# Capping the row gathers of the edge scores at four in flight

## The chip, the cores and the metric

The kernel runs on one core of one Trainium2 chip. The time is the device time of one execution in microseconds (us). A number given as "time before" is the median of three runs of the kernel before; rows of the trace come from one further execution that was profiled.

## What is computed

A graph of 12,500 nodes (256 numbers each) and 200,000 edges goes through two message-passing layers. The edges come sorted by `dst`. The change touches the first layer alone, and of it the scores. Cut to what matters:

```python
enh = node_features + 0.1 * query_emb[None, :]
Q = (enh @ Wq + bq).reshape(N, H, D)          # H = 4 heads of D = 64
K = (enh @ Wk + bk).reshape(N, H, D)
V = (enh @ Wv + bv).reshape(N, H, D)
mod_k = K[src] + 0.2 * rel_w[edge_relations][:, None, :]
scores = jnp.einsum('ehd,ehd->eh', Q[dst], mod_k) / D ** 0.5
...                                            # softmax of scores over each dst
agg = jax.ops.segment_sum(w[:, :, None] * V[src], dst, num_segments=N)
```

After it come the output projection, two layer norms, and a second layer that gathers rows by the other index, weighs them by a sigmoid and sums them.

## The kernel before

The program is a chain of stages with a barrier between them: `project` (Q, K and V of all nodes), `build_steps` (the order of the edges), `edge_scores`, `softmax_numerators`, `aggregate`, then the second layer's `build_steps`, `update_nodes`, `attend` and `finish`. The edges lie in tiles of P = 128, and U = 4 tiles are a group; there are G = 416 groups, so 1,664 tiles. All loops are written out in full in `edge_scores`, the stage of the change.

In that stage every engine goes through the groups g = 0, 1, 2, ... in order:

- **POOL** (line 696) issues four gathers for each group, one for each tile k = 0 to 3. A gather is an indirect DMA that fetches 128 rows of `kv_rows` (K and V of one node side by side, 512 float32, 2 KB a row, so 256 KB a gather) into `rows[g % KV_RING][:, k, :]`. The ring has KV_RING = 5 groups. From the sixth group on POOL first waits for `scored` (line 693: VectorE has finished the group that held the buffers) and for `v_stored` (line 694: the V half of those buffers is back in HBM). All four gathers of a group add to one semaphore, `rows_in[g % 5]`.
- **SP** issues the load of `spread` three groups ahead (line 663; the ids of a group's edges, broadcast over the partitions, 96 KB), then waits for the whole of `rows_in` (line 678), and stores the V half of the group's rows to `v_edges` (line 679, 512 KB in pieces of 1 KB) for the stage `aggregate`.
- **ScalarE** makes one-hot matrices of the ids (lines 709 and 713, `apart` and `hot`), **TensorE** picks the relation rows and Q rows by them (lines 808 and 810), and **VectorE** waits for both TensorE and `rows_in` (lines 784 and 785), adds, multiplies and reduces (lines 786, 789, 791), and puts one step of a merge sort for the second layer behind each group (lines 748, 751, 769, 771).

So POOL is free to run ahead of the rest by the five groups of the ring: nothing but lines 693 and 694 holds it back. The wait and the gathers read:

```python
for g in range(G):
    if g >= KV_RING:
        pool.wait_ge(scored, g - KV_RING + 1)
        pool.wait_ge(v_stored[g % KV_RING], 16 * (g // KV_RING))
    for k in range(U):
        pool.indirect_dma_start(out=rows[g % KV_RING][:, k, :], ...).then_inc(rows_in[g % KV_RING], 16)
```

Of the kernel before, what the change touches and what calls it, by code (L numbers as in the profile page):

```python
# [22 lines left out]
U = 4  # L23
# [8 lines left out]
KV_RING = 5  # L32
SPREAD = 4
PAIRS = U // 2
# [584 lines left out]
def edge_scores(nc, t, rel_w):  # L619


    with ExitStack() as ctx:
# [6 lines left out]
        def sem(name):  # L629
            t["spent"].append(ctx.enter_context(nc.semaphore(name)))  # L630
            return t["spent"][-1]
# [8 lines left out]
        ps_q = [pb(f"ps_q{u}", [P, U, D]) for u in range(2)]  # L640
        ps_rel = [pb(f"ps_rel{u}", [P, U, DH]) for u in range(2)]
        weights_in, rel_ready, rel_zeroed = sem("rel_in_sem"), sem("rel_ready"), sem("rel_zeroed")
        rows_in, rows_used = [nc.alloc_semaphore(name=f"s_rows_in{u}") for u in range(KV_RING)], sem("s_rows_used")
        minus_ready, apart_ready, hot_ready = (sem(f"s_{n}") for n in ("minus_ready", "apart_ready", "hot_ready"))
        v_stored, spread_in = [sem(f"s_v_stored{u}") for u in range(KV_RING)], [sem(f"s_spread_in{u}") for u in range(SPREAD)]
        picked, picked_used, scored = sem("s_picked"), sem("s_picked_used"), sem("s_scored")
# [7 lines left out]
        @block.sync  # L654
        def _(sp):
            sp.wait_ge(rel_zeroed, 1)
            for half in range(2):
                sp.dma_start(rel_in[half * R:(half + 1) * R, half, :], rel_w).then_inc(weights_in, 16)

            def spread(g):  # L660
                if g >= SPREAD:
                    sp.wait_ge(apart_ready, g - SPREAD + 1)
                sp.dma_start(spreads[g % SPREAD][:, :, :].rearrange("p n e -> p (n e)"),
                             t["what_rows"][g, :, :, :].rearrange("h n e -> h (n e)").unsqueeze(1).broadcast_to([2, R, IDS * P]))\
                    .then_inc(spread_in[g % SPREAD], 16)

            for g in range(SPREAD - 1):
                spread(g)
            for g in range(G):
                if g + SPREAD - 1 < G:  # L670
                    spread(g + SPREAD - 1)
                if g == MERGED_AT + 4:
                    sp.wait_ge(merged, 1)
                    sp.dma_start(t["sorted_keys"].rearrange("(p f) -> p f", f=F), keys[MERGED_IN][:, :]).then_inc(keys_out, 16)
                if g == MERGED_AT + 24:
                    sp.wait_ge(keys_out, 16)
                    sp.dma_start(t["local0"], t["local0_in"]).then_inc(local_in, 16)
                sp.wait_ge(rows_in[g % KV_RING], 16 * U * (g // KV_RING + 1))
                sp.dma_start(t["v_edges"][g * U * P:(g + 1) * U * P, :].rearrange("(k p) d -> p k d", p=P),
                             rows[g % KV_RING][:, :, D:2 * D]).then_inc(v_stored[g % KV_RING], 16)  # L680
            for u in range(KV_RING):
                sp.wait_ge(v_stored[u], 16 * len(range(u, G, KV_RING)))
            sp.wait_ge(local_in, 16)

        @block.gpsimd
        def _(pool):
            nc.gpsimd.memset(rel_in[:, :, :], 0.0).then_inc(rel_zeroed, 1)
            nc.gpsimd.iota(minus_p[:, :], [[1, 1]], base=-1, channel_multiplier=-1,
                           allow_small_or_imprecise_dtypes=True).then_inc(minus_ready, 1)

            for g in range(G):
                if g >= KV_RING:
                    pool.wait_ge(scored, g - KV_RING + 1)
                    pool.wait_ge(v_stored[g % KV_RING], 16 * (g // KV_RING))
                for k in range(U):
                    pool.indirect_dma_start(out=rows[g % KV_RING][:, k, :], out_offset=None, in_=t["kv_rows"],  # L696
                                            in_offset=bass.IndirectOffsetOnAxis(ap=t["other0"][:, g * U + k:g * U + k + 1], axis=0))\
                        .then_inc(rows_in[g % KV_RING], 16)

        @block.scalar  # L700
        def _(act):
# [19 lines left out]
        @block.vector  # L721
        def _(dve):
            def halves(now, distance, first, end):
                return (z[:, first:end].rearrange("p (n two d) -> p n two d", two=2, d=distance) for z in (pair[now], pair[1 - now]))

            def merge():


                flips, done, now = 0, 0, MERGES[0][1]
                for k in range(FREE + 1, LOGN + 1):  # L730
                    for q in range(4):
                        v = pair[now][:, q * F // 4:(q + 1) * F // 4]
                        if done:
                            dve.wait_ge(exchanged, done)
                        dve.tensor_scalar(v, v, two_signs[:, k - FREE - 1:k - FREE], None, ALU.mult).then_inc(to_flip, 1)
                        yield
                    yield
                    yield
                    now = 0
                    for j in range(k - FREE - 1, -1, -1):  # L740
                        parts = 4 if j in (0, k - FREE - 1) else 1
                        for q in range(parts):
                            if j == k - FREE - 1:
                                dve.wait_ge(flip_copied, 4 * flips + q + 1)
                            else:
                                dve.wait_ge(exchanged, done)
                            a, b = halves(now, 1 << j, q * F // parts, (q + 1) * F // parts)
                            dve.tensor_tensor(b[:, :, 0, :], a[:, :, 0, :], a[:, :, 1, :], ALU.min)
                            if parts == 1:
                                yield  # L750
                            last = dve.tensor_tensor(b[:, :, 1, :], a[:, :, 0, :], a[:, :, 1, :], ALU.max)
                            if j == 0:
                                last.then_inc(to_flip, 1)
                            elif q == parts - 1:
                                last.then_inc(exchanged, 1)
                            yield
                        if j:
                            done += 1
                        now = 1 - now
                    flips += 2  # L760
                    for _ in range(4):
                        yield
                    dve.wait_ge(flip_copied, 4 * flips)
                    now = 0
                    for j in range(FREE - 1, -1, -1):
                        if j < FREE - 1:
                            dve.wait_ge(exchanged, done)
                        a, b = halves(now, 1 << j, 0, F)
                        dve.tensor_tensor(b[:, :, 0, :], a[:, :, 0, :], a[:, :, 1, :], ALU.min)
                        yield  # L770
                        dve.tensor_tensor(b[:, :, 1, :], a[:, :, 0, :], a[:, :, 1, :], ALU.max).then_inc(exchanged, 1)
                        done += 1
                        now = 1 - now
                        yield
                assert now == MERGED_IN
                dve.wait_ge(exchanged, done)
                dve.sem_inc(merged, 1)
                yield

            merging = merge()  # L780
            for g in range(G):
                key = rows[g % KV_RING][:, :, 0:D]
                by_head = key.rearrange("p k (h d) -> p k h d", h=H)
                dve.wait_ge(picked, g + 1)
                dve.wait_ge(rows_in[g % KV_RING], 16 * U * (g // KV_RING + 1))
                dve.tensor_tensor(by_head, by_head, ps_rel[g % 2][:, :, :].unsqueeze(2).broadcast_to([P, U, H, DH]), ALU.add)\  # L786
                    .then_inc(rows_used, 1)
                dve.wait_ge(rows_used, g + 1)
                dve.tensor_tensor(key, key, ps_q[g % 2][:, :, :], ALU.mult).then_inc(picked_used, 1)  # L789
                dve.wait_ge(picked_used, g + 1)  # L790
                dve.tensor_reduce(t["score"][:, g * U * H:(g + 1) * U * H].rearrange("p (k h) -> p k h", h=H), by_head, AX.X, ALU.add)\  # L791
                    .then_inc(scored, 1)
                if 1 <= g <= MERGED_AT:
                    next(merging)
            dve.wait_ge(scored, G)
# [892 lines left out]
```

## Time and profile before

| | us |
|---|---|
| Time before, median of 3 runs (lowest, highest) | 6402.79 (6401.99, 6404.04) |
| The profiled execution's own time | 6404.14 |
| Its span, first to last instruction | 6402.3 |
| The stage of the scores in it, first gather to last score | 348 to 2861 |

The page of the profile gives the span 68% TensorE, 69% VectorE, 39% ScalarE and 66% POOL busy. These are averages over stages with different limits. A row of the groups of instructions reads: line, engine, operation, what is written and read, how often; then busy time, mean time of one, and the idle time of the engine just before them with what ended most of it. In the timeline each row has its start, its duration, and in brackets the idle time before it and what ended that. For DMAs the profile tells the time from the start of the issuing instruction to the landing of the last part.

### The profile page before, as it was taken

The page shows a single profiled execution, that of the slowest core. Times are in us where ns is not written, and L with a number is a line of the kernel's source. Part 1 is how long each engine was busy: PE and PEld are TensorE (multiplying, and loading weights), DVE is VectorE, ACT ScalarE, POOL GpSimd, SP SyncE. Part 2 cuts the span into 40 slices and gives each one's busy share as a digit, 9 for nine tenths or more (in the row PEclk, how much of TensorE's full clock was granted, in tenths as well). Part 3 has the DMA queues.
Part 4 walks back from the last instruction along what each step waited for, and adds up shares of the span by engine and source line. Part 5 has one row for each costly group of instructions (what it writes and reads, how often), then busy time and mean ns, then how long its engine had stood idle before and what let it go on. Part 6 is the DMA issues. An engine that isn't in the chain of part 4 may idle for free. (4 is left out here: it accounts for less than half of the span.)

```text
span 6402.3 us, 68406 instructions
## 1 busy us (share of the span) xinstructions
PE 4368.6 (68%) x14703; PEld 2952.3 (46%) x14703; DVE 4413.6 (69%) x9217; ACT 2510.2 (39%) x5966; POOL 4213.6 (66%) x4007
## 2 busy tenths in 40 slices
PE   9856666566566655664999997996666666666663
PEld 5544444444444444442666664443343333334341
DVE  8857777777777756668888887994555555555557
ACT  2133333333333323334888884772222222222223
POOL 0056667676666766643988884556777777777773
PEclk9977777777777777766999998997777777777776
DMA  4478888888888888872887883335666666666664
GB/s 147 126 232 281 279 277 278 280 280 279 278 278 280 283 275 281 278 233 86 247 248 245 248 247 103 102 94 159 162 162 161 162 162 162 162 162 163 162 162 141
DMA packets 863738, 1336.69 MB, mean 209 GB/s; under 512 B 88283, under 2 KB 640467, under 8 KB 863017
## 3 DMA queue, kind: packets, MB, share of 16 engines
q0 software_dynamic: 208288, 644.62, 35.2%
q1 hardware_dynamic: 588137, 572.24, 28.1%
q10 hardware_dynamic: 66914, 115.46, 6.1%
q8 instruction: 135, 2.21, 0.2%
q14 instruction: 264, 2.16, 0.1%
HBM read 1059.09 MB, written 272.90 MB: 208 GB/s over the span
## 5 line engine op out<-in xcount | busy, mean ns | idle before, releaser
L696 POOL DMA_INDIRECT s_rows<-kv_rows,other x1664 | 1685.2, 1013 | 812.4 <-issue 469.8
L1485 POOL DMA_INDIRECT t_rows<-xj_rows,other x1564 | 1491.6, 954 | 492.5 <-issue 476.1
L1587 PE MATMUL ps_xsum<-t_rows,t_att 128*128 x3328 | 1266.4, 536 | 705.6 <-DVE t_att L1540 705.6
L1587 PEld LDWEIGHTS ps_xsum<-t_rows,t_att 128*128 128x128 f32 x3328 | 774.0, 259 | 1198.3 <-issue 904.3
L1540 DVE SCALAR_TENSOR_TENSOR t_att<-iota,local,t_att 128x128 f32<-128x128 f32 x1664 | 577.2, 347 | 946.9 <-ACT t_att L1519 944.5
L810 PE MATMUL ps_q<-node_tab,hot 128*128 x3328 | 1174.4, 517 | 0.0
L1519 ACT ACTIVATE t_att<-t_att,t_rows 128x128 f32<-128x128 f32 x1664 | 531.2, 389 | 1425.0 <-SPq L1472 1412.8
L808 PE MATMUL ps_rel<-rel,hot 128*128 128x128 f32 x1664 | 386.8, 371 | 1007.7 <-ACT hot L713 931.0
L709 ACT ACTIVATE apart<-spread,minus_p 128x768 bf16<-128x768 uint8 x416 | 388.8, 935 | 1684.2 <-DMA spread<-what_rows 1684.2
L786 DVE TENSOR_TENSOR s_rows<-s_rows,ps_rel 128x1024 f32<-128x1024 f32 x416 | 507.3, 1219 | 727.2 <-PE ps_q L810 726.4
L810 PEld LDWEIGHTS ps_q<-node_tab,hot 128*128 128x128 f32 x3328 | 862.5, 272 | 156.4
L1135 PE MATMUL ps_sum<-a_terms,a_hot 128*128 128x260 f32 x3328 | 830.1, 392 | 71.6 <-DVE node_tab L1116 47.5
L808 PEld LDWEIGHTS ps_rel<-rel,hot 128*128 128x128 f32 x1664 | 299.0, 254 | 1198.9 <-issue 833.2
L1060 POOL TENSOR_TENSOR a_terms<-a_terms,score 128x1024 f32<-128x1024 f32 x416 | 781.7, 1902 | 103.7 <-DMA a_terms<-v_edges 89.4
L1116 DVE TENSOR_TENSOR node_tab<-node_tab,ps_sum 128x260 f32 x1664 | 705.2, 424 | 154.8 <-PE ps_sum L1135 53.0
L1135 PEld LDWEIGHTS ps_sum<-a_terms,a_hot 128*128 128x128 f32 x3328 | 600.0, 190 | 301.7 <-issue 214.5
L1554 DVE TENSOR_TENSOR node_tab<-node_tab,ps_xsum 128x256 f32 x1664 | 688.0, 413 | 2.1 <-DVE node_tab L1554 0.6
L789 DVE TENSOR_TENSOR s_rows<-s_rows,ps_q 128x1024 f32<-128x1024 f32 x416 | 507.8, 1221 | 14.2
L791 DVE TENSOR_REDUCE score<-s_rows 128x16 f32<-128x1024 f32 x416 | 507.5, 1220 | 14.2
L1069 ACT ACTIVATE a_far<-iota,keys 128x128 bf16<-128x128 f32 x1456 | 469.3, 389 | 4.7 <-PEq L829 4.7
L713 ACT ACTIVATE hot<-apart,ones 128x768 f32<-128x768 bf16 x416 | 388.9, 935 | 13.5
L1082 ACT ACTIVATE a_hot<-a_far,ones 128x512 f32<-128x512 bf16 (+1 forms) x416 | 278.1, 668 | 140.7 <-PE ps_sum L1135 134.4
(225 smaller groups left out, 3628.7 us busy)
## 6 DMA issues: line engine op xcount, KB each, us to landing
v_edges<-s_rows SPq DMA_DIRECT2D x416, 512.0 KB, 13.4
a_terms<-v_edges SPq DMA_DIRECT2D x416, 512.0 KB, 4.3
t_att<-a_rows ACTq DMA_DIRECT2D x416, 256.0 KB, 3.6
spread<-what_rows SPq DMA_DIRECT2D x416, 96.0 KB
s_rows<-kv_rows,other POOLq DMA_INDIRECT x1664, 5.3
t_rows<-xj_rows,other POOLq DMA_INDIRECT x1564, 3.3
kv_rows<-kv_out SPq DMA_DIRECT2D x97, 256.0 KB, 2.0
xj_rows<-n_hx SPq DMA_DIRECT2D x97, 130.0 KB, 2.4
```

Of the source, the lines that this page charges most:

```text
L696: pool.indirect_dma_start(out=rows[g % KV_RING][:, k, :], out_offset=None, in_=t["kv_rows"], in_offset=bass.IndirectOffsetOnAxis(ap=t["oth ...
L789: dve.tensor_tensor(key, key, ps_q[g % 2][:, :, :], ALU.mult).then_inc(picked_used, 1)
L808: nc.tensor.matmul(ps_rel[g % 2][:, 2 * j:2 * j + 2, :], hot[g % 2][:, U + j, :], rel_02[:, :, :], start=True, stop=True)
L810: last = nc.tensor.matmul(ps_q[g % 2][:, k, :], hot[g % 2][:, k, :], q[k], start=True, stop=True)
L1060: nc.gpsimd.tensor_tensor(by_head, by_head, weight.unsqueeze(3).broadcast_to([P, U, H, DH]), ALU.mult).then_inc(weighed, 1)
L1116: dve.tensor_tensor(acc, acc, ps_sum[g % 2][:, k, 0:AW], ALU.add).then_inc(added, 1)
L1135: last = nc.tensor.matmul(ps_sum[g % 2][:, k, 0:AW], hot[g % 4][:, k, :], terms[g % DEEP][:, k, :], start=True, stop=True)
L1485: pool.indirect_dma_start(out=rows[:, at:at + XW], out_offset=None, in_=t["xj_rows"], in_offset=bass.IndirectOffsetOnAxis(ap=t["other1"][: ...
L1519: last = nc.scalar.activation(att[g % ATT_RING][:, k, :], att[g % ATT_RING][:, k, :], ACT.Sigmoid, bias=a2[k])
L1540: dve.scalar_tensor_tensor(w, t["iota"][:, :], t["local1"][:, g * U + k:g * U + k + 1], w, ALU.is_equal, ALU.mult)\
L1554: dve.tensor_tensor(acc, acc, ps_sum[g % 4][:, k, :], ALU.add).then_inc(added, 1)
L1587: nc.tensor.matmul(ps_sum[g % 4][:, k, :], att[g % ATT_RING][:, k, :], xj[k], start=True, stop=True)\
```

## The change

Each buffer's semaphore `rows_in[u]` becomes two, one for the tiles 0 and 1 of a group and one for the tiles 2 and 3 (PAIRS = 2). Before the tiles 0 and 2 of every group but the first, POOL waits until the two gathers of the same half of the group before have landed in full. At that point at most the other half of the group before is still under way, so with the two that follow there are at most four. SP (ahead of the store) and VectorE (ahead of the add) now wait for both halves' semaphores in place of one. No instruction changes its place on its engine, no transfer changes its size, and the numbers computed are the same.

```diff
-        rows_in, rows_used = [nc.alloc_semaphore(name=f"s_rows_in{u}") for u in range(KV_RING)], sem("s_rows_used")
+        rows_in = [[nc.alloc_semaphore(name=f"s_rows_in{u}_{half}") for half in range(2)] for u in range(KV_RING)]
+        rows_used = sem("s_rows_used")
...
-                sp.wait_ge(rows_in[g % KV_RING], 16 * U * (g // KV_RING + 1))
+                for half in range(2):
+                    sp.wait_ge(rows_in[g % KV_RING][half], 16 * PAIRS * (g // KV_RING + 1))
...
                 for k in range(U):
+                    if g and k % PAIRS == 0:
+                        pool.wait_ge(rows_in[(g - 1) % KV_RING][k // PAIRS], 16 * PAIRS * ((g - 1) // KV_RING + 1))
                     pool.indirect_dma_start(out=rows[g % KV_RING][:, k, :], out_offset=None, in_=t["kv_rows"],
                                             in_offset=bass.IndirectOffsetOnAxis(ap=t["other0"][:, g * U + k:g * U + k + 1], axis=0))\
-                        .then_inc(rows_in[g % KV_RING], 16)
+                        .then_inc(rows_in[g % KV_RING][k // PAIRS], 16)
...
-                dve.wait_ge(rows_in[g % KV_RING], 16 * U * (g // KV_RING + 1))
+                for half in range(2):
+                    dve.wait_ge(rows_in[g % KV_RING][half], 16 * PAIRS * (g // KV_RING + 1))
```

## Rows read from the trace of the kernel before

**Rows 1.** Windows, four stretches: length, busy time by engine, clock, DMA share, GB/s.
```profile
core 0: us, PE busy (x) PEld busy (x) DVE busy (x) ACT busy (x) POOL busy (x), PEclk, DMA share, GB/s
0.00:348.00 348.00, 302.86 (x1164) 189.16 (x1164) 272.40 (x372) 73.09 (x211) 7.14 (x23) 0.94 0.43 130
348.00:2861.00 2513.00, 1513.02 (x5216) 1154.91 (x5216) 1769.90 (x1564) 804.42 (x889) 1685.20 (x1664) 0.75 0.87 278
2861.00:4100.00 1239.00, 1050.28 (x4162) 720.47 (x4162) 1037.34 (x2626) 897.90 (x2632) 897.15 (x584) 0.93 0.63 192
4100.00:6402.00 2302.00, 1502.49 (x4163) 887.79 (x4161) 1333.92 (x4657) 734.84 (x2236) 1624.10 (x1737) 0.76 0.58 154
```

**Rows 2.** One line's instructions: the gathers of the scores on POOL, L696.
```profile
L696 POOL DMA_INDIRECT s_rows<-kv_rows,other x1664: 951/957/1986, 348.3 to 2844.4; - x185
its engine sat idle before it (us, times) until:
  issue: 469.8, 1410
  DMA v_edges<-s_rows: 251.1, 164
  DVE score L791: 91.4, 90
...
DMA to landing us min/median/max: 4.2/5.3/8.3
```

**Rows 3.** The page's groups of instructions: who waits for whom in the stage.
```profile
L709 ACT ACTIVATE apart<-spread,minus_p 128x768 bf16<-128x768 uint8 x416 | 388.8, 935 | 1684.2 <-DMA spread<-what_rows 1684.2
...
L786 DVE TENSOR_TENSOR s_rows<-s_rows,ps_rel 128x1024 f32<-128x1024 f32 x416 | 507.3, 1219 | 727.2 <-PE ps_q L810 726.4
```

**Rows 4.** One line's instructions: the stores of V on SP, L679, from 500 to 2800 us.
```profile
L679 SPq DMA_DIRECT2D v_edges<-s_rows x383: 816/3817/9114, 497.8 to 2797.0; - x192
...
DMA to landing us min/median/max: 11.1/13.4/16.3
```

**Rows 5.** Waits of SP's queue: the line that waits, for whom, us, times, longest.
```profile
SPq L679 <- DMA s_rows<-kv_rows,other: 5.9, 2, 4.0
```

**Rows 6.** Timeline of POOL, 1506 to 1515 us: gathers in order.
```profile
1506.10 0.96 POOL L696 DMA_INDIRECT s_rows<-kv_rows,other  x1 [0.30 <-issue]
1508.84 0.95 POOL L696 DMA_INDIRECT s_rows<-kv_rows,other  x1 [1.79 <-DMA v_edges<-s_rows]
1510.10 1.76 POOL L696 DMA_INDIRECT s_rows<-kv_rows,other  x1 [0.30 <-issue]
1512.17 0.95 POOL L696 DMA_INDIRECT s_rows<-kv_rows,other  x1 [0.30 <-issue]
...
1514.69 1.95 POOL L696 DMA_INDIRECT s_rows<-kv_rows,other  x1 [0.30 <-DVE score L791]
```

**Rows 7.** Timeline of SP, and that one store of V alone, L679.
```profile
1494.53 3.56 SPq L679 DMA_DIRECT2D v_edges<-s_rows  x1
...
DMA to landing us min/median/max: 13.6/13.6/13.6
```

**Rows 8.** L696, the stage's very first gather alone.
```profile
L696 POOL DMA_INDIRECT s_rows<-kv_rows,other x1: 1125/1125/1125, 348.3 to 348.3; - x1
...
DMA to landing us min/median/max: 4.2/4.2/4.2
```

**Rows 9.** L696, the fourth gather of one group alone, in mid stage.
```profile
L696 POOL DMA_INDIRECT s_rows<-kv_rows,other x1: 957/957/957, 1506.1 to 1506.1; - x1
...
DMA to landing us min/median/max: 5.5/5.5/5.5
```

**Rows 10.** Windows: the first four gathers' stretch, columns as in rows 1.
```profile
348.00:352.50 4.50, 0.00 (x0) 0.00 (x0) 0.00 (x0) 0.31 (x1) 3.30 (x4) 0.50 0.62 93
```

**Rows 11.** The second layer's gathers, L1485, 130 KB each, 4600 to 6000 us.
```profile
L1485 POOL DMA_INDIRECT t_rows<-xj_rows,other x1114: 942/946/1112, 4600.0 to 5999.9; - x186
...
DMA to landing us min/median/max: 2.7/3.3/5.1
```

## Prediction

> **What bounds the kernel now.** I read the windows by stage first. The scores take 2513 us of the span, and no compute engine is near full there: VectorE 1770, POOL 1685, TensorE 1513, ScalarE 804 us. The 16 DMA engines are: 0.87 busy, against 0.43 to 0.63 in the other stretches [rows 1]. From the first gather to the last there are 2844.4 - 348.3 = 2496.1 us and 1663 steps [rows 2], 1.50 us a gather, 6.00 us a group of four. That is the pace to compare with.
>
> The waits say who is late. VectorE waits 726 us for TensorE's picks, and ScalarE, ahead of TensorE, 1684 us for the spread ids [rows 3]; these come over SP's queue. SP is behind as well: its stores of V are 3.8 us in the issuing alone and land 13.4 us after the start [rows 4], two groups later, yet SP waited for gathered rows only twice in the whole stage [rows 5]. So the rows always lie there before SP, and likewise VectorE, asks for them. POOL is ahead by what the ring allows and is stopped from the far end: 164 times, 251 us, by a store of V that hasn't landed, and 90 times, 91 us, by a score [rows 2]. The stage is bound by what the DMA engines move in the two queues, with SP's the late one; the gathers have slack.
>
> **What the change adds: a chain through the gather's latency.** It removes no work and no byte. It adds 830 waits on POOL (two for each of 415 groups), and one more wait for each group on SP and on VectorE. Waits that are already met cost nothing that I can see: the gather at 1514.69 stands behind two waits and has the same 0.30 us before it as a gather with none [rows 6]. The added waits of SP and VectorE come with the later of two halves, which is when the one wait of now ends. Behind the waiting instruction on POOL there are only further gathers. Who waits for those: SP's store, and behind it in SP's order the spread ids of four groups on, and VectorE's add.
>
> What counts is when an added wait is not met. The first tile of a half starts when the second tile of the same half, one group earlier, has landed. So one group takes, at the least:
>
> - first gather of the half to the second: 1.26 us (from 1508.84 to 1510.10) [rows 6];
> - the second one's start to its landing: L;
> - landing to POOL's next start. One wait shows it: the store started at 1494.53 and landed 13.6 us later, at 1508.13 [rows 7], and the gather that waited for it started at 1508.84 [rows 6]: 0.71 us.
>
> The period is **1.97 us + L**. Now it is 6.00, so the chain stays hidden only if L is under 4.0 us. Its two copies, one for each half, run side by side with the same period, and the four issues of a group need only 4 x 1.26 = 5.04 us, so they don't push each other.
>
> **L, bounded from both sides.** The median over the stage is 5.3 us [rows 2]; that gives 7.27 us a group, 1.27 more than now, x 415 = +527 us. The four gathers of a group share one semaphore now, so the landing told for the first three is worked out by counting, and only the fourth is sure to be its own: 5.5 us [rows 9], which gives 7.47, +610 us. At the low end stands the first gather of the stage, with nothing gathered ahead of it and no store yet: 4.2 us [rows 8], 6.17 us a group, +71 us.
>
> The Trainium skill bears on that count: *DMA: Bandwidth & Descriptors*, "Why a DMA increments its semaphore by 16 and not by 1", says that with two DMAs in flight on one semaphore early parts of the later one fill the count of the earlier. By that rule 5.5 is the number to use, and the sum would be the +610 above; the trace's fourth gather agrees with it.
>
> Between the ends I go by load. At a slower pace the same bytes keep the DMA engines less busy: 0.87 x 6.00 / 7.1 = 0.74. The lone gather had 0.62 about it [rows 10], the stage's 0.87 [rows 1]. A straight line from (0.62, 4.2) to (0.87, 5.3 to 5.5) gives at 0.74 about 4.7 to 4.8, so 6.7 to 6.8 us a group. No drop at all gives 7.3 to 7.5. I take 7.1, the middle, which means L = 5.1; I stay nearer to the stage's rows since the stores run on beside the gathers, as they do not in the row of 4.2. **Sum: 1.1 us x 415 groups = +456 us.**
>
> What goes in return: POOL's 251 and 91 us of waiting for stores and scores. They are not on top, they lie inside the 6.00 us. With a period of 7.1 the queue of SP has over a microsecond more for each group, so stores land sooner, and these waits should nearly vanish; the wait for rows takes their place. The next thing late is the rows themselves, for SP and VectorE. VectorE has 1770 / 416 = 4.3 us of work a group and TensorE 3.6 [rows 1], so neither becomes the bound. The other stages start later, and are as long as before. The profiled execution took 6404.1 us, 1.8 over its span of 6402.3 and 1.4 over the median of the runs, so against that median: 6402.8 + 456 = **6859 us**.
>
> **Rivals.**
>
> *A, latency falls nearly to that of the lone gather.* With two to four gathers under way, a light queue on SP and engines two thirds busy, L could be 4.2 to 4.8 us, the period 6.2 to 6.8, and the time 6402.8 + 0.2 to 0.8 x 415: 6486 to 6735 us. For it: the second layer's gathers, half the size, land in 3.3 us beside engines that are 0.62 busy [rows 11]. Against it: in mid stage the fourth gather at 1506.10 had nothing issued behind it for 2.7 us, and still took 5.5 [rows 6, 9]. The Trainium skill speaks for it: *DMA: Bandwidth & Descriptors*, "Latency and other measured facts", has the HBM access at 0.2 us on average and 2 us at high load, with a smaller fixed cost at lighter load; the trace leans that way (4.2 against 5.3).
>
> *B, no difference.* The chain closes at about 6.0 us, L just at 4.0, or the waits fall so late that they are met: within 13 us of 6403. In the profile it would need each gather to land quicker than the lone one.
>
> *C, faster.* Fewer gathers in the queues leave the DMA engines to SP's stores and spread ids, which are what ScalarE, TensorE and VectorE wait for now; the 342 us that POOL waits at the ring's end go, and nothing replaces them. It decides at L = 4.0 us, in POOL's wait ahead of tiles 0 and 2. With L = 3.3, as in the second layer [rows 11], the chain would need 5.27 us, above POOL's 5.04 and VectorE's 4.3, and the time would be 6402.8 - 0.73 x 415 = 6100 us. Against it: no gather of this size in the stage landed in less than 4.2 us [rows 2], and the bytes are the same. A page comes out on this side: *DMA: Bandwidth & Descriptors* of the Trainium skill, "Anatomy of one DMA", gives 2.0 us and the bytes over 436 GB/s, an estimate of 2.6 us for 256 KB, 3.6 with 0.96 for the issue, which would leave the chain hidden. The trace doesn't agree: 4.2 at the very least.
>
> That the change doesn't do what it says isn't a case of its own: the waits stand in POOL's order, and where they are met they are case B.
>
> **How the numbers follow.** The forecast (6.8 to 7.6 us a group, 6735 to 7067 us) gets 0.73, rival A 0.17, B 0.05, C 0.05. A measurement of this kernel can tell about 0.2%, 13 us, from no change; B is inside that, all of A and of the forecast outside. So faster 0.05, same 0.05, slower 0.90. The range runs from 6550 us (6.35 us a group, which takes in two thirds of A) to 7060 us (7.58, above the sure 5.5 us); left out are B, C, the lowest part of A and a few hundredths above.
>
> **What would show it.** Right: the gathers of the stage start 6.8 to 7.6 us a group apart; POOL's idle time ahead of them ends with DMA rows and no longer with stores or scores; SP's L679 and VectorE's L786 now wait for rows; the stores land well under 13 us; the DMA share of the stage falls to 0.7 to 0.8; the other stages keep their lengths. The step on L is wrong if the landing of the second gather of a half isn't near 5.1 us. The whole is wrong if the pace stays at 6.0 us with POOL's idle time still ended by stores.

## The result and the profile after

The changed kernel takes 7189.36 us (median of 8 runs, 7184.81 to 7199.08) against 6402.63 us before (8 runs, 6398.43 to 6404.04): a ratio of 1.1231, 95% interval 1.1219 to 1.1244. It is slower, as forecast, but by 787 us and not by 456, and 129 us above the top of the range.

First the windows by stage of the kernel after (columns as in [rows 1]):

```profile
0.00:348.00 348.00, 302.95 (x1164) 188.83 (x1164) 272.42 (x372) 73.25 (x211) 7.13 (x23) 0.94 0.43 130
348.00:3650.00 3302.00, 1828.74 (x5219) 1367.07 (x5220) 1777.50 (x1564) 804.32 (x889) 1732.94 (x1664) 0.67 0.79 212
3650.00:7190.00 3540.00, 2541.56 (x8322) 1593.47 (x8320) 2371.78 (x7281) 1633.07 (x4866) 2521.55 (x2320) 0.83 0.60 167
```

The whole loss lies in the scores: 3302 us in place of 2513. What comes before is the same, and what comes after takes 3540 us against 1239 + 2302 = 3541 [rows 1]. The DMA engines fell from 0.87 to 0.79 busy, and from 278 to 212 GB/s. Now the gathers' own line on POOL, then who waits on VectorE and in SP's queue, then the stores of V on SP:

```profile
L700 POOL DMA_INDIRECT s_rows<-kv_rows,other x1664: 951/957/1786, 348.0 to 3638.6; - x185
its engine sat idle before it (us, times) until:
  DMA s_rows<-kv_rows,other: 1265.8, 776
  issue: 293.4, 888
...
DMA to landing us min/median/max: 3.4/6.0/9.3
```

```profile
DVE s_rows L791 <- DMA s_rows<-kv_rows,other: 1479.5, 414, 7.0
...
SPq L680 <- DMA s_rows<-kv_rows,other: 2881.1, 416, 8.8
```

```profile
L681 SPq DMA_DIRECT2D v_edges<-s_rows x416: 354/361/399, 359.1 to 3645.1; - x139
...
DMA to landing us min/median/max: 2.9/3.2/8.3
```

The gathers' starts are (3638.6 - 348.0) / 1663 x 4 = 7.91 us a group apart, against 6.00 [rows 2]; 1.91 us x 415 groups is 793 us, all of the loss. POOL no longer waits for stores or scores at all, but for landed rows: 1266 us in 776 idle stretches. Of these, 413 lie ahead of tile 2 and make 1146 us; nearly all the others are the 0.30 us that stand ahead of any gather. VectorE waits for rows in 414 of 416 groups, SP in all. SP issues a store in 0.36 us in place of 3.8, and it lands after 3.2 us in place of 13.4 [rows 4]: no earlier store is under way any more when it starts.

One period shows where the 7.91 us go. The timeline of POOL over a little more than one group:

```profile
1925.55 1.77 POOL L700 DMA_INDIRECT s_rows<-kv_rows,other  x1 [0.30 <-issue]
1929.74 0.95 POOL L700 DMA_INDIRECT s_rows<-kv_rows,other  x1 [2.42 <-DMA s_rows<-kv_rows,other]
1930.99 0.96 POOL L700 DMA_INDIRECT s_rows<-kv_rows,other  x1 [0.30 <-DMA s_rows<-kv_rows,other]
1932.25 0.95 POOL L700 DMA_INDIRECT s_rows<-kv_rows,other  x1 [0.31 <-issue]
1933.51 1.78 POOL L700 DMA_INDIRECT s_rows<-kv_rows,other  x1 [0.30 <-issue]
1937.70 0.96 POOL L700 DMA_INDIRECT s_rows<-kv_rows,other  x1 [2.41 <-DMA s_rows<-kv_rows,other]
```

The two halves no longer run apart. Four gathers follow one another at 1.26 us: the tiles 2 and 3 of one group (1929.74, 1930.99) and the tiles 0 and 1 of the next (1932.25, 1933.51). Then POOL waits 2.4 us for the landing of tile 3. Only the second half's wait is late; the wait ahead of tile 0 is met by the time POOL comes to it. The landing of that tile 3 and, below, the store that SP issues in the same period:

```profile
L700 POOL DMA_INDIRECT s_rows<-kv_rows,other x1: 957/957/957, 1931.0 to 1931.0; - x1
...
DMA to landing us min/median/max: 6.4/6.4/6.4
```

```profile
1929.55 0.36 SPq L681 DMA_DIRECT2D v_edges<-s_rows  x1
1929.96 0.50 SPq L664 DMA_DIRECT2D spread<-what_rows  x1
1937.53 0.36 SPq L681 DMA_DIRECT2D v_edges<-s_rows  x1
```

So the period is 1.26 us from tile 2 to tile 3, 6.4 us for tile 3 to land, and 1937.70 - (1930.99 + 6.4) = 0.3 us to the next start: 7.96 in this instance. And SP's store starts at 1929.55, 0.19 us ahead of tile 2 at 1929.74, since one landing, that of the second half, releases both; the load of `spread` follows right behind the store, at 1929.96. The DMA engines from there on, in windows of a microsecond:

```profile
1929.74:1930.74 1.00, 0.00 (x0) 0.00 (x0) 1.00 (x1) 0.39 (x1) 0.95 (x1) 1.00 0.46 164
1930.74:1931.74 1.00, 0.00 (x0) 0.00 (x0) 0.97 (x2) 0.00 (x0) 0.75 (x1) 1.00 1.03 344
1931.74:1932.74 1.00, 0.61 (x5) 0.61 (x6) 0.97 (x2) 0.00 (x0) 0.69 (x2) 1.00 1.25 141
1932.74:1933.74 1.00, 1.00 (x4) 0.82 (x4) 1.00 (x2) 0.00 (x0) 0.69 (x2) 0.53 1.28 74
1933.74:1934.74 1.00, 1.00 (x4) 0.73 (x4) 0.72 (x1) 0.00 (x0) 1.00 (x1) 0.50 0.29 27
1934.74:1935.74 1.00, 1.00 (x4) 0.62 (x2) 0.00 (x0) 0.00 (x0) 0.55 (x1) 0.50 0.44 167
1935.74:1936.74 1.00, 0.43 (x2) 0.00 (x0) 0.00 (x0) 0.55 (x1) 0.00 (x0) 0.76 1.05 418
1936.74:1937.70 0.96, 0.00 (x0) 0.00 (x0) 0.14 (x1) 0.93 (x2) 0.00 (x1) 1.00 0.94 333
```

A window counts each packet whole, with its bytes and its time, where the packet starts, so the last two columns tell when transfers begin. The store begins in the first two windows, at up to 344 GB/s. In the next three little begins, down to 27 GB/s; the shares of 1.25 and 1.28 come from a dozen gather packets that take long. By the packets in the trace, these begin between 1932.2 and 1933.8, take up to 3.1 us where the usual one takes 0.16, and all end at 1935.4 to 1935.6. Then the gathers go on at 418 and 333 GB/s. What does move in this hole, from 1932.3 to 1935.7, are the 128 packets of the load of `spread`. So store and gathers, which ran beside each other before at 278 GB/s, now take turns, with a hole between them.

### The profile page after: what moved, and what is told of

It reads as the page before. It is cut to its first block and busy times, and to the rows that moved or that the text cites. A ratio compares the mean times of both kernels' runs of the same rounds, so it can differ in the third digit from the quotient of the medians.

```text
span 7190.5 us, 68822 instructions
## 1 busy us (share of the span) xinstructions
PE 4673.2 (65%) x14703; PEld 3149.4 (44%) x14703; DVE 4421.7 (61%) x9217; ACT 2510.6 (35%) x5966; POOL 4261.6 (59%) x4007
## 5 line engine op out<-in xcount | busy, mean ns | idle before, releaser
L700 POOL DMA_INDIRECT s_rows<-kv_rows,other x1664 | 1732.9, 1041 | 1559.1 <-DMA s_rows<-kv_rows,other 1265.8
L813 PE MATMUL ps_rel<-rel,hot 128*128 128x128 f32 x1664 | 468.3, 431 | 1472.1 <-DVE s_rows L794 1451.0
L815 PE MATMUL ps_q<-node_tab,hot 128*128 x3328 | 1409.7, 601 | 0.0
L815 PEld LDWEIGHTS ps_q<-node_tab,hot 128*128 128x128 f32 x3328 | 1022.7, 322 | 211.4
L813 PEld LDWEIGHTS ps_rel<-rel,hot 128*128 128x128 f32 x1664 | 351.5, 295 | 1709.8 <-DVE s_rows L794 1688.4
```

Source lines behind the costliest of these rows:

```text
L813: nc.tensor.matmul(ps_rel[g % 2][:, 2 * j:2 * j + 2, :], hot[g % 2][:, U + j, :], rel_02[:, :, :], start=True, stop=True)
L815: last = nc.tensor.matmul(ps_q[g % 2][:, k, :], hot[g % 2][:, k, :], q[k], start=True, stop=True)
```

## The experiments

Two theories. **The store's burst**: the store, no longer late, goes ahead of the gathers that the same landing releases and lengthens their landing. **The burst of four**: four gathers in a row queue behind each other, whatever the store does. A third possible cause has no run of its own: **the load of `spread`**, which SP issues right behind the store, so that the same landing releases it too. The results, with the pace worked out from the first and the last start of the gathers as above:

| run | us | ratio to before (95%) | us a group |
|---|---|---|---|
| before | 6402.63 | | 6.00 |
| the change | 7189.36 | 1.1231 (1.1219 to 1.1244) | 7.91 |
| semaphores split, no waits on POOL | 6400.39 | 0.9997 (0.9987 to 1.0007) | 6.01 |
| wait ahead of tile 2 alone | 7193.81 | 1.1236 (1.1214 to 1.1259) | 7.93 |
| cap of four, no store | 6592.93 | 1.0298 (1.0277 to 1.0318) | 6.45 |
| cap of eight | 6402.85 | 0.9998 (0.9988 to 1.0008) | 6.00 |
| cap of four, store after the score | 6829.65 | 1.0665 (1.0648 to 1.0683) | 7.07 |
| cap of six | 6401.29 | 0.9999 (0.9990 to 1.0009) | 6.01 |
| cap of four, each gather for itself | 6926.2 | 1.0826 (1.0808 to 1.0844) | 7.27 |
| cap of four, store in two halves | 7127.62 | 1.1134 (1.1111 to 1.1156) | 7.76 |
| no cap, no store | 6100.46 | 0.9528 (0.9501 to 0.9556) | 5.29 |
| cap of four, two tiles stored | 6881.65 | 1.0748 (1.0717 to 1.0780) | 7.19 |
| store after the score, rows' wait first | 6742.17 | 1.0531 (1.0500 to 1.0561) | 6.82 |

**1. The semaphores alone.**

```diff
-                    if g and k % PAIRS == 0:
-                        pool.wait_ge(rows_in[(g - 1) % KV_RING][k // PAIRS], 16 * PAIRS * ((g - 1) // KV_RING + 1))
```

> The two semaphores for each buffer stay, and so do the doubled waits of SP and VectorE, but POOL's two added waits are taken out. Both theories (the store's burst, the burst of four gathers) put the whole loss on POOL's waits: 6403 us, within 13. Rival, the loss comes from the semaphores themselves (SP or VectorE reading two, or landings counted in another way): 6500 us or more.

No difference. The two semaphores and the doubled waits of SP and VectorE cost nothing; the loss is that of POOL's waits.

**2. Only the second half's wait.**

```diff
-                    if g and k % PAIRS == 0:
+                    if g and k == PAIRS:
```

> Only the wait ahead of tile 2 stays; the one ahead of tile 0 is taken out. In the changed kernel tile 0 starts 1.46 us after the landing it waits for, so its wait is nearly always met: if one chain through the second half sets the pace, 7.9 us a group as before and about 7190 us. If the two chains each hold something back, the pace falls below 7.5 us a group and the time below 7020 us.

7193.81 us at 7.93 us a group: the wait ahead of tile 0 costs nothing beside the other. One chain sets the pace, not two.

**3. No store.** The aggregation then reads other rows in place of the stored ones (that edit isn't shown).

```diff
-                sp.dma_start(t["v_edges"][g * U * P:(g + 1) * U * P, :].rearrange("(k p) d -> p k d", p=P),
-                             rows[g % KV_RING][:, :, D:2 * D]).then_inc(v_stored[g % KV_RING], 16)
...
-                    pool.wait_ge(v_stored[g % KV_RING], 16 * (g // KV_RING))
```

> The cap of four stays, and SP's store of V in the stage of the scores is left out (the aggregation then reads the first rows of kv_rows in place of the stored ones, and POOL's ring waits for the scores alone). Theory 1, the store is released by the same landing as the next gathers and goes ahead of them on the DMA engines: the second half's landing falls from 6.4 to about 5.2 us and the pace from 7.9 to about 6.7 us a group, the stage to about 2800 us. Theory 2, four gathers issued in one burst queue behind each other, whatever else moves: landing stays at 6.2 us or more, pace 7.6 to 7.9.

The pace fell to 6.45 us a group, and the landing with it. Read gather by gather, tile 3 lands after 4.8 us on average over the stage, against 6.4 in the change, where 7.91 - 1.26 - 0.3 gives the same 6.4. (Here the sum gives 4.9, a little high, as in 127 groups the long wait is ahead of tile 0.) The burst of four alone doesn't hold 6.2; the store makes 1.6 us of the landing. The gathers' line of this run, and windows of one period, in which tile 2 started at 1765.01:

```profile
L695 POOL DMA_INDIRECT s_rows<-kv_rows,other x1664: 951/957/2000, 344.8 to 3028.2; - x185
its engine sat idle before it (us, times) until:
  DMA s_rows<-kv_rows,other: 597.4, 525
...
DMA to landing us min/median/max: 3.2/4.5/8.2
```

```profile
1766.00:1767.00 1.00, 0.00 (x0) 0.00 (x0) 0.96 (x2) 0.44 (x1) 0.73 (x1) 1.00 0.92 80
1767.00:1768.00 1.00, 0.60 (x5) 0.60 (x6) 0.97 (x2) 0.00 (x0) 0.69 (x2) 1.00 0.78 83
1768.00:1769.00 1.00, 1.00 (x6) 0.86 (x5) 1.00 (x3) 0.00 (x0) 0.70 (x2) 0.69 0.44 146
```

The hole is there without any store: little begins for over two microseconds, while the packets of `spread` move from 1766.2 to 1770.0 and gather packets take up to 2.0 us. Over the stage there are 10.5 gather packets of more than 1 us a group in this run, 11.2 in the change, 9.0 in run 9, which has neither cap nor store, and 2.1 before. In the change 99% of the time in such packets falls between the first and the last packet of a load of `spread`; these stretches cover 44% of the stage. So the store doesn't make the hole, it goes ahead of it: the last of the long packets ends 5.5 us after tile 2's start with the store and 4.2 us without (medians).

**4. A cap of eight.**

```diff
-                    if g and k % PAIRS == 0:
-                        pool.wait_ge(rows_in[(g - 1) % KV_RING][k // PAIRS], 16 * PAIRS * ((g - 1) // KV_RING + 1))
+                    if g >= 2 and k % PAIRS == 0:
+                        pool.wait_ge(rows_in[(g - 2) % KV_RING][k // PAIRS], 16 * PAIRS * ((g - 2) // KV_RING + 1))
```

> The same waits two groups back in place of one: at most eight gathers in flight. Both theories: one turn of the chain may now last two groups, so with a landing of up to 7 us it needs (1.26 + 7 + 0.3) / 2 = 4.3 us a group, under the 6.0 of now; 6403 us within 20, and POOL's idle time ended by stores and scores again. Rival, any wait for landed rows costs POOL time in itself: 6500 us or more.

No difference, as the chain has it: its turn may last two groups.

**5. The same bytes at another moment.** SP waits for the group's score ahead of its store:

```diff
+                sp.wait_ge(scored, g + 1)
                 sp.dma_start(t["v_edges"][g * U * P:(g + 1) * U * P, :].rearrange("(k p) d -> p k d", p=P),
```

> The cap of four stays with all of its bytes; SP's store of V waits for the group's score as well, so that it starts some 4 us after the rows land in place of at once. Theory 1a, what hurts is the moment of the store (it runs ahead of the gathers that the same landing releases): the second half's landing falls from 6.4 to 5.0 to 5.5 us and the pace from 7.9 to 6.5 to 7.1 us a group, 6600 to 6860 us. Theory 1b, what hurts is its bytes, at any moment: landing 6.2 us or more, pace 7.6 us or more, over 7070 us.

6829.65 us, 7.07 us a group, with every byte moved: the moment costs, and not the bytes alone. SP works in order, so the load of `spread` behind the store moved with it, and the run doesn't tell the two apart. The second half stopped being the late one, which I had not foreseen. The timeline of POOL in this run:

```profile
1767.43 0.95 POOL L701 DMA_INDIRECT s_rows<-kv_rows,other  x1 [1.29 <-DMA s_rows<-kv_rows,other]
1768.69 0.96 POOL L701 DMA_INDIRECT s_rows<-kv_rows,other  x1 [0.30 <-issue]
...
1774.86 0.96 POOL L701 DMA_INDIRECT s_rows<-kv_rows,other  x1 [2.69 <-DMA s_rows<-kv_rows,other]
```

```profile
L701 POOL DMA_INDIRECT s_rows<-kv_rows,other x1: 957/957/957, 1768.7 to 1768.7; - x1
...
DMA to landing us min/median/max: 5.4/5.4/5.4
```

POOL now waits ahead of tile 0, at 1774.86, for tile 1 of the group before, which started at 1768.69 and landed 5.4 us later. From that landing to the start there are 0.77 us, not 0.3; run 11 takes that up. Over the stage the landing is 7.07 - 1.26 - 0.77 = 5.0 us.

**6. A cap of six.** POOL waits for the half three halves back:

```diff
-                    if g and k % PAIRS == 0:
-                        pool.wait_ge(rows_in[(g - 1) % KV_RING][k // PAIRS], 16 * PAIRS * ((g - 1) // KV_RING + 1))
+                    if k % PAIRS == 0 and 2 * g + k // PAIRS >= 3:
+                        pair_no = 2 * g + k // PAIRS - 3
+                        pool.wait_ge(rows_in[pair_no // 2 % KV_RING][pair_no % 2], 16 * PAIRS * (pair_no // 2 // KV_RING + 1))
```

> POOL waits for the half group three halves back: at most six gathers in flight. The chain's turn then lasts three halves, a group and a half: with a landing of 6.4 us it needs 2/3 x (1.26 + 6.4 + 0.3) = 5.3 us a group, under 6.0. Theory of the chain: 6403 us within 20. Rival, a cap costs in proportion to the gathers that it holds back: 6550 us or more.

No difference. Six in flight, like eight, cost nothing and gain nothing: by the sums of runs 4 and 6 their chains, 4.3 and 5.3 us a group, stay under the pace.

**7. Each gather for itself.** A semaphore for each tile, and each gather waits for the same tile of the group before:

```diff
-                    if g and k % PAIRS == 0:
-                        pool.wait_ge(rows_in[(g - 1) % KV_RING][k // PAIRS], 16 * PAIRS * ((g - 1) // KV_RING + 1))
+                    if g:
+                        pool.wait_ge(rows_in[(g - 1) % KV_RING][k], 16 * ((g - 1) // KV_RING + 1))
```

> Still four in flight, but each gather waits for the one four before it, with a semaphore for each tile (20 in place of 10). The 1.26 us between the two gathers of a half drop out of the chain: landing + 0.3 to 0.7 us a group. With a landing of 6.4 us that is 6.7 to 7.1 us a group, 6690 to 6860 us; if the spacing also brings the landing down to 5.5 us, 6.0 to 6.2 and 6403 to 6480 us. If the number in flight itself is what costs, nothing changes: about 7190 us.

Faster than the change by 263 us, though less than expected: 7.27 us a group. The 1.26 us did drop out of the chain, but the slowest tile's landing did not stay at 6.4: 7.27 - 0.3 = 7.0 us.

**8. The store in two halves.** (The counts of `v_stored` that POOL and SP wait for double; not shown.)

```diff
-                for half in range(2):
-                    sp.wait_ge(rows_in[g % KV_RING][half], 16 * PAIRS * (g // KV_RING + 1))
-                sp.dma_start(t["v_edges"][g * U * P:(g + 1) * U * P, :].rearrange("(k p) d -> p k d", p=P),
-                             rows[g % KV_RING][:, :, D:2 * D]).then_inc(v_stored[g % KV_RING], 16)
+                for half in range(2):
+                    sp.wait_ge(rows_in[g % KV_RING][half], 16 * PAIRS * (g // KV_RING + 1))
+                    first = g * U + half * PAIRS
+                    sp.dma_start(t["v_edges"][first * P:(first + PAIRS) * P, :].rearrange("(k p) d -> p k d", p=P),
+                                 rows[g % KV_RING][:, half * PAIRS:(half + 1) * PAIRS, D:2 * D]).then_inc(v_stored[g % KV_RING], 16)
```

> The cap of four stays; SP stores V in two halves of 256 KB, each as soon as its half of the rows has landed. The first half lands over a microsecond before the second, so that half of the store's burst is out of the way earlier. Theory 1a (the moment): the second half's landing falls by about half of the excess, to some 5.8 us, pace about 7.3 us, 6940 us. Theory 1b (the bytes): unchanged, 7.9 us and 7190 us.

A miss: 7.76 us a group, a quarter of the 0.6 us that I expected to win. I had the order of the halves wrong. In the change's period above, tile 1 (started at 1933.51, landed 5.2 us later, at 1938.71) comes in after POOL has already started the next tile 2 (1937.70). So the first half's store isn't out of the way earlier: in one period of this run it is issued at 1925.23, 1.1 us after tile 2 and 0.2 us ahead of tile 3, and is under way until 1931.0, nearly as long as the landing of tile 3 that the chain waits for (1925.40 to 1931.7).

**9. Neither cap nor store.** The edits of runs 1 and 3 together.

> POOL's added waits and SP's store of V in the stage of the scores are both left out (the aggregation reads the first rows of kv_rows; POOL's ring waits for the scores alone). If the transfers of the two queues together set the 6.0 us a group of the kernel before, the pace falls to what POOL's issuing needs, 5.04 to 5.4 us a group, and the time to 6000 to 6150 us. If something else set it (the scores' own chain over ScalarE, TensorE and VectorE), the pace stays above 5.7 us. Beside the run that keeps the cap and leaves the store out (6.45 us a group) it gives what the cap costs without any store: 1.0 to 1.4 us a group.

6100.46 us, 5.29 us a group; POOL is issuing all the time (507.3 us of idle, all of it the 0.30 ahead of each gather) and waits for nobody:

```profile
L693 POOL DMA_INDIRECT s_rows<-kv_rows,other x1664: 952/957/1996, 347.0 to 2547.0; - x185
its engine sat idle before it (us, times) until:
  issue: 507.3, 1664
```

So the store sets the 6.00 us of the kernel before, by its transfer beside the gathers or by POOL's wait for it (the run takes out both), and the cap by itself, without any store, costs 6.45 - 5.29 = 1.16 us a group.

**10. Half of the store, at the same moment.** SP stores the tiles 0 and 1 alone, when both halves have landed; the aggregation again reads other rows (not shown).

```diff
-                sp.dma_start(t["v_edges"][g * U * P:(g + 1) * U * P, :].rearrange("(k p) d -> p k d", p=P),
-                             rows[g % KV_RING][:, :, D:2 * D]).then_inc(v_stored[g % KV_RING], 16)
+                sp.dma_start(t["v_edges"][g * U * P:(g * U + PAIRS) * P, :].rearrange("(k p) d -> p k d", p=P),
+                             rows[g % KV_RING][:, 0:PAIRS, D:2 * D]).then_inc(v_stored[g % KV_RING], 16)
```

> The cap of four stays; SP stores V of the tiles 0 and 1 alone, at the same moment as before (the aggregation reads the first rows of kv_rows). Theory 1a with the burst's length as the price: the second half's landing is half way between 6.4 (512 KB) and 4.8 us (none), 5.5 to 5.8 us, and the pace 7.0 to 7.3 us a group. If any store at that moment costs the same (a fixed price for going from writes to reads): landing 6.2 us or more, pace 7.7 or more.

7.19 us a group, and tile 3 lands after 5.7 us on average (the sum gives 7.19 - 1.26 - 0.3 = 5.6). With no store, 256 KB and 512 KB ahead of the gathers the landing is 4.8, 5.7 and 6.4 us: the price goes with the bytes of the burst.

**11. The order of POOL's waits.** On top of run 5, the rows' wait ahead of tile 0 is put before the two others:

```diff
+                if g:
+                    pool.wait_ge(rows_in[(g - 1) % KV_RING][0], 16 * PAIRS * ((g - 1) // KV_RING + 1))
                 if g >= KV_RING:
                     pool.wait_ge(scored, g - KV_RING + 1)
                     pool.wait_ge(v_stored[g % KV_RING], 16 * (g // KV_RING))
                 for k in range(U):
-                    if g and k % PAIRS == 0:
+                    if g and k == PAIRS:
```

> The cap of four with the store after the score, and ahead of tile 0 POOL's wait for the rows now comes before its waits for the score and the store, in place of behind them. There the start follows the landing by 0.76 us, ahead of tile 2, with a single wait, by 0.26. If the price hangs on the waits that stand between, the order changes it to 0.3 us or to 0.9 or more, and the pace moves from 7.07 to about 6.6 or 7.3 us a group. If it hangs on how many waits there are, whatever the order, nothing moves: 0.76 us and 7.07.

The order counts. POOL's timeline of this run and the landing of the gather at 1766.86:

```profile
1766.86 0.95 POOL L703 DMA_INDIRECT s_rows<-kv_rows,other  x1 [0.30 <-issue]
...
1772.60 0.96 POOL L703 DMA_INDIRECT s_rows<-kv_rows,other  x1 [2.27 <-DMA s_rows<-kv_rows,other]
```

```profile
L703 POOL DMA_INDIRECT s_rows<-kv_rows,other x1: 952/952/952, 1766.9 to 1766.9; - x1
...
DMA to landing us min/median/max: 5.5/5.5/5.5
```

1766.86 + 5.5 = 1772.36, and the next tile 0 starts at 1772.60: 0.24 us in place of 0.77. Over the stage the medians are 0.26 us (413 long waits) and 0.76 us (393 in run 5). The pace went from 7.07 to 6.82 and not to 6.6, since the landing rose to 6.82 - 1.26 - 0.24 = 5.3 us: about half of what the start won went into a longer landing.

## Why the prediction was right and where it was wrong

The mechanism was right in the main: a chain through the gather's latency takes over the pace of the stage, POOL's waits for stores and scores vanish, SP and VectorE come to wait for rows, the stores land early, and the other stages keep their lengths. Run 1 puts the loss on POOL's waits, runs 4 and 6 show that it is gone with six or eight in flight. Of what bounded the kernel before, run 9 bears out that the store holds the pace up: without it the uncapped stage falls to POOL's issuing. The DMA share of 0.79 lies within the 0.7 to 0.8 forecast by luck: the rule behind it, the same bytes in a longer time, gives 0.87 x 2513 / 3302 = 0.66 at the measured length, so the engines were busy longer for the same bytes.

Three terms of the period were off.

- **L, the landing.** I took 5.1 us, between 4.2 and 5.5, and called 5.5 the upper end; it is 6.4. This is the step that failed. For the first half's chain 5.5 was too low even at the old pace: with the semaphores split and nothing else changed (run 1), tile 1 lands after 6.0 us (median), and only tile 3 near 5.5. I let the landing fall with the load on the engines (the low point of that line, 0.62, belongs to a stretch with four gathers and not to a lone one [rows 10]), and noted as well that the stores would come out of their delay. I did not ask when they would then start: at the landing that also releases POOL, each time, 0.19 us ahead of the next gathers. Run 3 takes the store away (4.8 us), run 10 halves it (5.7), run 5 moves it with all its bytes, and the load of `spread` with it (pace 7.91 to 7.07). My 5.1 was close to what a cap would see without the store.
- **The start after the landing.** I took 0.71 us from a wait for a store; ahead of tile 2 it is 0.3. Run 11 shows why: the 0.71 belonged to a wait with another wait around it [rows 6, 7], and the chain runs through the half with a single one. This error hid part of the first: 1.97 + 6.4 would have made 8.4 us a group, or some 980 us of loss.
- **"Its two copies run side by side" and "don't push each other".** They fell into one burst of four, in which only the second half's wait is late (run 2). It left the form of the sum as it was, as one chain is enough.

Together: 7.91 us a group for the 7.1 that I had, 0.81 us x 415 = 336 us, which is what lies between 6859 and the measured 7189 within 10. Rival A, the landing falling to 4.2 to 4.8 us, had a point that run 3 bears out, 4.8 us when the store is gone; with the store the landing stayed far above it. (The range took in three quarters of A, not two thirds; nothing hangs on it.) Rival C needed a landing under 4.0 us over the stage, which no run showed. Splitting the semaphores and nothing else (run 1) left the time unchanged and raised the gathers' median landing from 5.3 [rows 2] to 5.5 us; by tile, only tile 1 moved clearly, from 5.15 to 5.99 us. So the shorter number was one of counting:

```profile
L698 POOL DMA_INDIRECT s_rows<-kv_rows,other x1664: 951/957/1992, 345.6 to 2842.7; - x185
...
DMA to landing us min/median/max: 3.6/5.5/7.9
```

This agrees with the Trainium skill (*DMA: Bandwidth & Descriptors*, "Why a DMA increments its semaphore by 16 and not by 1"), by which early completions of a later DMA fill the count of an earlier one on the same semaphore.

What stays open is the hole itself: why gather packets hardly get on for some two to three microseconds. It is there without the store (runs 3 and 9) and falls together with the load of `spread`, but no run leaves that load out or moves it alone. In the kernel before, packets of `spread` follow one another through 97% of the stage, with only 2.1 long gather packets a group, so the load alone doesn't explain it, and that it holds the gathers up isn't shown. A store of the same size to another memory was not tried either, so whether the store's price is the writing to HBM or its place in the queues isn't told apart. No version here beats the kernel before: the caps of six and eight tie with it, and run 9 is quicker because it leaves work out.

## What to carry to other kernels

When a wait is to cap transfers in flight, write down its chain (issue, landing, wake-up) and compare it with the pace of the stage: here four in flight need 7.9 us a group where the stage runs at 6.0, and six or eight cost nothing. A landing measured while another queue is late is no bound for the time when it is on time: ask what else the same landing releases, and what will then stand ahead of the transfer on the chain. If a store and the next loads hang on one event, moving the store by a few microseconds can win back much of what it costs there: 0.84 us a group (run 5) of the 1.46 that leaving it out saves (run 3).

## What the runs showed of the hardware that was not expected

- A 512 KB store just ahead of 256 KB gathers adds 1.6 us to their landing (4.8 to 6.4 us), and half the store about half of that (5.7 us; runs 3 and 10).
- With or without that store, some gather packets take up to 2 or 3 us where the usual one takes 0.16: some 11 a group in the change and in run 3, while a load of 96 KB in 128 packets is under way. Why is open.
- On POOL the time from a landing to the start of the waiting gather hangs on the order of the waits: 0.26 us when the late wait comes first or alone (run 11, the change), 0.76 us when it comes behind two that are already met (run 5).
- Stores with no earlier store under way (the change) land in 3.2 us and take SP 0.36 us to issue; with earlier ones under way the same store takes 3.8 us to issue and 13.4 us to land [rows 4].
